# In the last stage of a tile, the fourth round's operands are loaded behind the first half's output stores and the next two token loads

**Profile.** One profiled execution on the slowest core, in us unless ns is written; L12 is line 12 of the kernel. 1 busy time (PEld: TensorE's weight loads), 2 busy tenths in 40 slices (PEclk: granted clock), 3 DMA queues, 4 the chain that ended last, 5 costly groups with the idle time before them and its releaser, 6 DMA issues.

```text
span 2877.2 us, 51852 instructions; the slowest of 8 cores (2842.7 to 2877.2 us)
## 1 busy us (share of the span) xinstructions
PE 2812.8 (98%) x17576; PEld 1714.4 (60%) x17576; DVE 2072.3 (72%) x3143; ACT 903.3 (31%) x1300; POOL 421.0 (15%) x612
## 2 busy tenths in 40 slices
PE   7999999999999999999999999999999999999999
PEld 3433444444444444446888864488888445888864
DVE  7568788767588887686675677766667686675668
ACT  6446777656201111421111133111111421111111
POOL 6211222211122222000010010010000000010100
PEclk8888899889999999999999999999999999999999
DMA  8498899755499997377566554865655467666687
GB/s 283 171 248 231 253 275 262 200 177 165 161 269 282 283 277 244 121 236 254 187 211 205 169 194 134 278 220 185 199 190 187 143 215 257 189 203 187 183 270 263
DMA packets 215713, 623.16 MB, mean 217 GB/s; under 512 B 54944, under 2 KB 56992, under 8 KB 209824
## 3 DMA queue, kind: packets, MB, share of 16 engines
q1 hardware_dynamic: 143360, 333.54, 38.9%
q0 software_dynamic: 68352, 272.67, 29.1%
q10 hardware_dynamic: 3744, 13.63, 1.6%
HBM read 454.08 MB, written 157.29 MB: 212 GB/s over the span
## 4 chain that ended last, share of the span: by engine, by line
PE 86%; DMA 5%; DVE 5%; issue 2%; ACT 1%; DVEq 0%; ACTq 0%; POOL 0%; SPq 0%; POOLq 0%
PE pd L1026 34%; PE pd L1004 13%; PE pd L1012 12%; PE pd L1036 11%; PE pd L895 9%; PE pd L790 3%; PE pd L811 2%; DMA ring<-w2c 2%; PE pd L954 1%; DMA r1d<-stage 1%; DMA w1c<-w8s 1%; PE pd L928 1%; DMA w1d<-db 1%; ACT w8s L1138 0%; DMA ring<-w1c 0%
## 5 line engine op out<-in xcount | busy, mean ns | idle before, releaser
L1284 ACT ACTIVATE snap<-pd,s_scales 128x512 f32<-128x512 f32 x588 | 403.3, 687 | 1658.8 <-PE pd L1026 834.2
L1026 PE MATMUL pd<-jitP,ring 128*128 128x256 f16 x5376 | 596.2, 273 | 7.6 <-DMA ring<-w1c 4.2
L1026 PEld LDWEIGHTS pd<-jitP,ring 128*128 128x128 fp8e4 x5376 | 526.5, 98 | 70.4 <-issue 8.9
L1026 PE MATMUL pd<-r0P,ring 128*128 128x256 f16 x4032 | 447.5, 273 | 0.3 <-DVE stage L1852 0.3
L1026 PEld LDWEIGHTS pd<-r0P,ring 128*128 128x128 fp8e4 x4032 | 394.3, 98 | 47.2 <-issue 1.0
L1036 PE MATMUL pd<-ring,op 128*128 128x512 fp8e4 x1792 | 392.3, 381 | 11.8 <-DMA ring<-w2c 9.6
L1012 PE MATMUL pd<-r0P,ring 128*128 128x512 f16 x1792 | 387.1, 379 | 1.0 <-ACT snap L1284 1.0
L1036 PEld LDWEIGHTS pd<-ring,op 128*128 128x128 f16 x1792 | 175.4, 98 | 227.8 <-issue 20.8
L1012 PEld LDWEIGHTS pd<-r0P,ring 128*128 128x128 fp8e4 x1792 | 175.3, 98 | 212.7 <-issue 1.5
L1004 PE MATMUL pd<-xr,ring 128*128 128x512 f16 x1024 | 236.0, 383 | 0.2 <-ACT squares L1240 0.2
L1004 PE MATMUL pd<-xcP,ring 128*128 128x512 f16 x768 | 182.4, 380 | 5.8 <-ACT snap L1284 2.4
(11 more groups left out here) (198 smaller groups left out, 3133.0 us busy)
## 6 DMA issues: line engine op xcount, KB each, us to landing
ring<-w1c SPq DMA_DIRECT2D x182, 512.0 KB, 4.8
ring<-w1d SPq DMA_DIRECT2D x168, 512.0 KB, 4.2
ring<-w2c SPq DMA_DIRECT2D x112, 512.0 KB, 5.2
r1d<-stage POOLq DMA_DIRECT2D x128, 256.0 KB, 5.0
op<-r1d POOLq DMA_DIRECT2D x16, 2048.0 KB, 11.3
raw<-kraw POOLq DMA_DIRECT2D x56, 512.0 KB, 7.6
din<-w1c POOLq DMA_DIRECT2D x28, 1024.0 KB, 9.5
xring<-x_extra SPq DMA_DIRECT2D x32, 512.0 KB, 8.3
```

The source lines that it names most:

```text
L1026: mm = te.matmul(bank[:, mi * 256:(mi + 1) * 256], w[:, at:at + 128], rhs, start=(prod in OPENS and kt == 0 and mi == 0), stop=(prod in (" ...
L1284: sc.activation(snap[i][q][:], banks[0][q], AF.Copy, scale=scale).then_inc(s_snap, 1)
```

**Timings so far.**

| | before |
|---|---|
| time, median of 3 runs | 2869.4 us |
| the profiled execution's own time | 2878.79 us |
| its span, on the slowest core | 2877.2 us |
| spans of the 8 cores | 2842.7 to 2877.2 us |
| TensorE matmul busy | 2812.8 us (98%) |
| VectorE, ScalarE, GpSimd busy | 72%, 31%, 15% |
| the chain that ended last | matmuls 86%, DMA 5%, VectorE 5% |
| idle before the last stages' matmuls (L1036) | 11.8 us, of it 9.6 us until a weight load `ring<-w2c` |
| DMA over the span | 217 GB/s |

**Computes.**

```python
def attn(x):                                   # x: layer norm of the tokens, 1024 features
    k, v, q = (fft(x @ W.T + b) for W, b in ((Wk, bk), (Wv, bv), (Wq, bq)))
    y = cumsum(k * v, axis=1) * conj(q)
    y = y / (1e-9 + sqrt(sum(abs(y) ** 2, axis=-1, keepdims=True)))
    return real(ifft(y)) / sqrt(1024)
def ffn(x):                                    # k0: 2048x4096, k1: 4096x4096, k2: 4096x1024, bool
    h = s0 * (concatenate([x, -x], -1) @ where(k0, 1, -1)); h = relu(h) * 2
    h = s1 * (h @ where(k1, 1, -1));                        h = relu(h) * 2
    return s2 * (h @ where(k2, 1, -1))
xn = layernorm(x)
return x + attn(xn) + ffn(xn)
```

**Patch.** In the second of four rounds' turn of GpSimd (`x == 1`), for the tiles 0, 1 and 2, the load of the fourth round's operands moves behind the four output stores and the two token loads. Nothing else differs.

```diff
                 elif x == 1:
                     load_part(t, 4)
                     load_part(t, 5)
-                    load_operands(t, 3)
                     store_out(t, 0)
                     load_xa(t, 6)
                     load_xa(t, 7)
+                    load_operands(t, 3)
                 elif x == 2:
                     load_part(t, 6)
                     load_part(t, 7)
```

**Effect.** New time over old: 1.0055, so slower.

With the change the kernel is slower: the ratio of its time to that of the kernel before is 1.0055, with a 95% interval of 1.0033 to 1.0078. On the 2869.4 us of before that is 2885 us (2879 to 2892). Disturbed runs, in which one die's clock was lower, are left out of all ratios and mean spans; in the profile with the operand load made small it was the die of cores 0 to 3.

The account below looks back on a forecast made before the run. TensorE was taken to bound the last stages; per tile weights -4.1 us, operands +4 us and slow matmuls +1.8 us gave about +2 us, +6 us over three tiles, so 2875 us, range 2860 to 2888.

Parts of the forecast that it names:

- The operands come too late: Start of round four: operands, issued near 1299 instead of 1286.28 us, land at 1312 to 1316; TensorE waits, +4 us per tile.
- The wait for weights goes away, 4.1 us per tile: Round three of a last stage: the 2.34 us weight wait and slower matmuls behind it may go, -4.1 us per tile.
- The sum, +2 us per tile: Last stages of three tiles: weights -4.1, operands +4, slow matmuls +1.8 us, about +2 us per tile, +6 us in all.
- The clock: Round four, behind TensorE's wait for operands: slower matmuls again, +1.8 us per tile.

**Why the prediction was right in its direction, and which step failed.**

**The main cause.** The change moves the 2 MB operand load from the start of round three of a last stage to its second half, behind 2 MB of stores and 1 MB of tokens. There it no longer lands in 11.7 us but in 14.0 us (medians of 24 loads), and the weight loads issued just behind it are held up until about the time at which it has landed, for up to 13.8 us on the profiled core, where TensorE can bear 10.4 (three products of 3.45 us lie between a weight load's issue and its use). Operands and weights then land together, up to 4.2 us behind the moment at which round four could have started. TensorE's wait from round three on went from 3.1 and 3.5 us per core to 7.4 and 8.0 us (two profiles each), over the three tiles. With the operand load cut to an eighth in the new place the wait was 0.7 us, and the kernel's time could not be told from that of before (ratio 0.9998, 0.9946 to 1.0050). The longer wait is the part of the loss that the runs locate: the three stages took 4.9 us more per core, of some 14 us that the cores lost in the mean.

**The operands come too late: held.** I expected the load to be issued some 13 us later and to land in 13 to 17 us, a few us behind the start of round four. On the slowest core it was issued 10.1 us behind the first product of round three and landed 16.1 us later. VectorE waited for it in all 24 stages (three tiles on 8 cores), 12.8 us per core in sum. The operands were seldom the last to come, though: 6.6 of TensorE's 7.4 us ended with a weight load and 0.7 us with the operands, the two mostly landing within 1 us of each other.

**The wait for weights goes away, 4.1 us per tile: failed.** I took the wait of round three to come from the operand load and the stores together, and thought that it would go when they were parted. It moved with the operand load: it left round three, where it had stood in 13 places, and came back at the start of round four or one product ahead of it, in all 24 stages. With the operands loaded right behind the stores, early enough that nothing waited for them, the wait for weights was even larger, 12.3 us, and the kernel stayed 0.53 per cent above the one before. The reason is for the most part the size of the packets. With the operands right behind the stores the DMA engines took packets of the two queues nearly in turn, 76 to 74 in 4 us, and those of the operands have 16 KB, those of the weights 4 KB. The weights got 57 GB/s (median) for the 8 us in which the operands moved with the change; a 512 KB load every 3.45 us needs 152. With the operands right behind the stores, and the same 2 MB brought in four loads with packets of 4 KB, the weights got 130 GB/s in place of 72 and the wait fell from 12.3 to 4.0 us. And with round four's first two weight loads cut from 512 to 32 KB behind the operand load, the first still took 11.0 us (median) and landed with the operands: they are 128 packets of 16 KB, and it was 128 packets of 256 bytes. That the change's own wait has the same reason is carried over from these runs; the change was not run with small packets.

This is what the Trainium skill states in "DMA: Bandwidth & Descriptors", Queues, rings and completion order: an engine goes round the queues that have work, "at *packet* granularity". The trace agrees with 76 to 74 packets in that stretch; in others the weights had fewer, 62 to 80 in 4 us with the change and 24 to 74 in the kernel before.

**Why the same load cost less in its old place.** Before, the operands went first and the stores behind them: 35 and 37 GB/s for the weights for 8 us (medians of 24 stages, two profiles), less than with the change, but with the weights well ahead, and then stores with packets as large as the weights'. The last weight load issued ahead of the operand load took 3.9 and 4.2 us before (medians of 24 stages, two profiles) and 6.4 and 6.1 us with the change: stores and tokens had used up a part of the lead. Moving the token loads behind round three left the stores ahead of the operands, and the wait stayed at 6.9 us. This order of events is read from the traces; no run took the stores alone away.

**The sum, +2 us per tile: of the right sign, near in the stages by luck, too small in all.** The three stages took 4.2 and 5.6 us more per core (two profiles), against 6 us forecast, but both terms were too large. I took the 4.1 us of the slowest core's tile 0 for all tiles as the gain, though the wait before was 3.1 us per core over three tiles together and did not go; and I set 4 us per tile for the new wait, which was 7.4 us over three. On the whole the kernel lost 16 us (9 to 22) and not 6; I left out what happens outside the three stages. By the profiles, from the start of tile 0's last stage to the end a core takes 9.4 us more (1643.9 and 1643.5 against 1633.7 and 1635.0 us): 4.9 us in the three stages, 3.1 us between the last stages of tiles 2 and 3, the rest in small pieces. In the runs on one chip the cores' mean span rose by 13.9 us (2848.1 against 2834.2). The other 4.5 us are not located: they are in no stage that the profiles compare, and the time ahead of the first last stage differs by 13 to 21 us between the cores of one profile.

**The pairs of cores.** Before, in each pair (0 and 1, 2 and 3, and so on) one core waited and the other hardly did: in the second profile 10.0 and 0.9 us for cores 5 and 4. That draws the two apart, to 11 to 17 us at the end of tile 2. With the change both wait, and they stay 6 to 14 us apart. The stretch up to tile 3's last stage, where again operands and tokens come in one burst, takes 349 to 353 us per core in the two profiles of before, and 351 to 355 us in the two with the change. Over the 32 pairs of eight profiles (all but the one with the small operand load) the distance and the length of that stretch have a correlation of -0.93. The Trainium skill, "HBM Reference", Specifications, states that the two cores of a domain share its bandwidth; that could be behind this, but no run here shows it. That the distance is the cause, and not just what comes with it, was only argued: no run set the distance by itself.

**The clock: held as a direction.** I expected slow matmuls behind the new wait. Behind the wait of 4.20 us round four took 27.38 us instead of about 24.5, with a granted clock of 0.66 over the 10 us from 1303 to 1313, 1.00 before and behind. That is 2.9 us in this stage; in the other 23, behind waits of 0.3 to 3.8 us, the 112 matmuls took 24.5 to 26.6 us.

**What to carry to other kernels.**

A large load in another queue can hold up a stream of small loads for as long as it moves; when it is moved to another place, the stream's wait moves with it. Ask how much lead the stream has at that place and how large the packets of the two are: with the operands right behind the stores, cutting 2 MB from 16 KB into 4 KB packets took away two thirds of the wait. Making the small loads smaller does not help much if their number of packets stays. Look at all cores, not at the slowest alone: its wait here was more than twice the mean of the eight.

**What the runs showed of the hardware.**

- Between two queues the DMA engines shared packets rather than bytes: 76 to 74 packets, 1.14 to 0.29 MB in 4 us. The turns were not always even (80 to 62 and 74 to 24 in two other stretches of 4 us).
- A weight load of 128 packets of 256 bytes (32 KB), issued behind 128 packets of 16 KB (2 MB) in the other queue, took 11.0 us to land (median of 24), against 12.4 us for 512 KB in the same place.
- In a busy stretch a load's bytes said little of its own time: cut from 2 MB to 256 KB, the operand load still took 9.7 us to land, against 14.0 us (medians of 24).
- The two cores of a pair drew apart by themselves where one waited and the other did not, 3 to 8 us at the start of tile 0's last stage and 14 to 17 us at the end of tile 2's, in the first profile of the kernel before.
